# Cross-attention and a quantized feed-forward on one core: scores in row halves, maxima 1,024 columns at once

## The edit

- The scores: each head has 48 rows of its own (8 channels by 6 terms), one head of two in rows 0 to 47 of `qkx` and the other in rows 64 to 111; the zero blocks of `kx` and their clearing are gone. The first scores of a unit are two 256-column matmuls, not one of 512, and the instructions of first and second scores alternate, each time on the other row half.
- The maxima: one DVE reduction covers two PSUM banks (1,024 columns). All 32 columns of a pair are turned by one fp32 matmul in unit 9; ACT copies the high part in unit 10 and DVE takes the rest; one store and two loads carry them. Before, three DVE operations, two turns, one ACT copy, one store and one load did this for each of two batches.
- Q and K are projected by halves of a head (four matmuls with 64 output rows), so that the rotation needs no shuffle of rows; POOL does two products of 512 columns and two sums of 256.
- LayerNorm: sums and scales of all pairs are taken ahead of the steps, in three groups. From pair 4 on POOL makes `xn`, and in all pairs it makes `f_xn` and `xq_all`; before, ACT made the first two and DVE the third.
- The first scores run 8 units ahead, not 4, on four PSUM banks, not three. Q/K, V, the turned maxima and Wo share one bank. `o_raw` is copied at once. The weights are rounded in steps 1 to 4, not -2 to 1. The loops are unrolled.

```diff
+ROWS = HC * TERMS
+MROWS = 2
+HALF_C = HC // 2
+QK_ROWS = 2 * HEADS * HALF_C
...
+AT_QK, AT_V, AT_MT, AT_WO = 0, 7, 9, 13
 AT_PV = (8, 11, 13, 15)
 AT_PV_LATE = (2, 3, 5, 6)
...
+AT_BIAS, AT_O_COPY, AT_V_COPY, AT_M_HI = 2, 7, 8, 10
+AT_M_LO, AT_RDEN, AT_X1 = 10, 11, 14
+AT_STATS2, AT_ABSMAX2 = (0, 2), (8, 10, 12)
...
+LN_GROUPS = ((0, 1), (1, 4), (4, PAIRS))
+ACT_XN = 4
+WEIGHT_STEPS = (1, 2, 3, 4)
...
+                    heads = qk_scr[slot].rearrange("(z g e f) j h t -> e (f j h) (z g) t", z=2, g=G, e=2)
                     for e in range(2):
-                        half = ROWS // 2
-                        sp.dma_start(kx[half * e:half * e + half, slot, :, :, e, :].rearrange("r b h t -> r (b h) t"),
-                                     k_scr[slot][:, :, e].rearrange("b h c j t -> (c j) (b h) t")
+                        sp.dma_start(qkx[64 * e:64 * e + ROWS, slot].rearrange("r z g t -> r (z g) t"), heads[e]
                                      ).then_inc(qkx_loaded[slot], 16)
...
+                    p, slot = i + 1, (s + 1) % SLOTS
+                    sp.wait_ge(S["m_lo_done"], p + 1)
+                    sp.dma_start(m_scr[p % 2].rearrange("r m t -> m r t"), m_parts[:, :, :]).then_inc(S["m_stored"], 16)
+                    sp.wait_ge(S["m_stored"], 16 * (p + 1))
+                    for e in range(2):
+                        sp.dma_start(qkx[64 * e + ROWS:64 * e + ROWS + MROWS, slot, 0].rearrange("r g t -> r (g t)"),
+                                     m_scr[p % 2, :, UNITS * e:UNITS * e + UNITS].rearrange("r m t -> r (m t)")
+                                     ).then_inc(m_loaded[p % 2], 16)
...
+                    sp.dma_start(qk_scr[s][:, 0:2], parts[:, s, 0:2]).then_inc(S["parts_stored"], 16)
+                    q, k = slice(0, QK_ROWS), slice(QK_ROWS, 2 * QK_ROWS)
+                    for rows, own, high in ((q, 2, 4), (k, 4, 2)):
+                        sp.dma_start(qk_scr[s][rows, own:own + 2], parts[rows, s, 1:3]
                                      ).then_inc(S["parts_stored"], 16)
-                if live(i + 1):
-                    store_maxima(i + 1, 1)
-                    load_maxima(i + 1, (s + 1) % SLOTS, 1)
+                        sp.dma_start(qk_scr[s][rows, high:high + 2],
+                                     parts[rows, s, 0:1].broadcast_to([QK_ROWS, 2, 2, T])
+                                     ).then_inc(S["parts_stored"], 16)
...
-            def clear_kx(slot):
-                nc.gpsimd.memset(kx[:, slot].rearrange("p b h e t -> p (b h e t)").bitcast(F32), 0.0
-                                 ).then_inc(S["kx_cleared"], 1)
...
+                    nc.gpsimd.tensor_scalar(f_xn[:, :], x_all[:, i - 3, :], f_rstd[:, :], f_shift[:, :], ALU.mult, ALU.add
+                                            ).then_inc(S["g_norm"], 1)
...
+                    nc.gpsimd.tensor_tensor(qk_cos[:].rearrange("p h t -> p (h t)"), lin, cos_t, ALU.mult
+                                            ).then_inc(S["cos_done"], 1)
+                    nc.gpsimd.tensor_tensor(qk_sin[:].rearrange("p h t -> p (h t)"), lin, sin_t, ALU.mult
+                                            ).then_inc(S["sin_done"], 1)
+                    pool.wait_ge(S["sin_done"], p + 1)
+                    for h in range(2):
+                        nc.gpsimd.tensor_tensor(qk_rot[:, h, :], qk_cos[:, h, :], qk_sin[:, 1 - h, :], ALU.add
+                                                ).then_inc(S["rotated"], 1)
...
+                    nc.gpsimd.tensor_scalar(xn[:, p % SLOTS, :], x_all[:, p, :], mean_var[:, p, 0:1], rstd[:, p:p + 1],
+                                            ALU.subtract, ALU.mult).then_inc(S["xn_pool"], 1)
...
+                    nc.gpsimd.tensor_scalar(xq_all[:, i - 3, :], f_xn[:, :], -ROUND, 1.0, ALU.add, ALU.mult
+                                            ).then_inc(S["g_quant"], 1)
...
+                    if u == AT_O_COPY and live(i - 1):
+                        if i - 1 >= SLOTS:
+                            act.wait_ge(S["o_normed"], i - SLOTS)
                         act.wait_ge(S["pv_done"], 2 * i)
...
+                        nc.scalar.copy(o_raw[:, (s - 1) % SLOTS, :], psum[:, OB, :]).then_inc(S["o_copied"], 1)
...
+                    if u == AT_M_HI and live(i + 1):
+                        p = i + 1
+                        if p >= 1:
+                            act.wait_ge(S["m_stored"], 16 * p)
+                        act.wait_ge(S["mt_ready"], p + 1)
+                        nc.scalar.copy(m_parts[:, 0, :], psum[0:2 * UNITS, MB, 0:P]).then_inc(S["m_hi_done"], 1)
...
+                    d, v = 1 + (u + AHEAD) // UNITS, (u + AHEAD) % UNITS
+                    g, e = u // 2, u % 2
+                    p1, g1, e1 = i + d, v // 2, 1 - v % 2
                     if live(i):
-
                         n = UNITS * i + u
-                        if u % 8 == 0:
-                            pe.wait_ge(m_loaded[b], 16 * (i + 1))
-                        if positive(n - 1):
+                        if u == 0:
+                            pe.wait_ge(m_loaded[i % 2], 32 * (i // 2 + 1))
+                        if n >= 2:
                             pe.wait_ge(S["exp_done"], n - 1)
+                    if live(p1):
+                        if v == 0:
+                            pe.wait_ge(qkx_loaded[p1 % SLOTS], 32 * (p1 // SLOTS + 1))
+                        if v % 2 == 0 and G * p1 + g1 >= 2:
+                            pe.wait_ge(S["max_done"], G * p1 + g1 - 1)
+
+
+                    for k in range(ST):
+                        if live(i):
+                            mm2 = mm(psum[:, S2 + e, T * k:T * k + T],
+                                     qkx[64 * e:64 * e + ROWS + MROWS, s, 1, g, P * k:P * k + P],
+                                     qkx[64 * e:64 * e + ROWS + MROWS, s, 0, g, :], start=True, stop=True)
+                            if k == ST - 1:
+                                mm2.then_inc(S["s2_ready"], 1)
+                        if live(p1):
+                            mm1 = mm(psum[:, S1 + 2 * (g1 % 2) + e1, T * k:T * k + T],
+                                     qkx[64 * e1:64 * e1 + ROWS, p1 % SLOTS, 0, g1, P * k:P * k + P],
+                                     qkx[64 * e1:64 * e1 + ROWS, p1 % SLOTS, 1, g1, :], start=True, stop=True)
+                            if k == ST - 1:
+                                mm1.then_inc(S["s1_ready"], 1)
...
+                        for h in range(2):
+                            mm(psum[0:QK_ROWS, MB, T * h:T * h + T], wq_half[h], xn[:, p % SLOTS, :],
+                               start=True, stop=True)
+                            last = mm(psum[QK_ROWS:2 * QK_ROWS, MB, T * h:T * h + T], wk_half[h],
+                                      ctx_t[:, p % SLOTS, :], start=True, stop=True)
+                        last.then_inc(S["qk_ready"], 1)
...
-                            last = mm(psum[:, S2 + u % 2, T * k:T * k + T],
-                                      kx[0:ROWS + MROWS, s, b, hp, e, P * k:P * k + P],
-                                      qx[0:ROWS + MROWS, s, b, hp, :], start=True, stop=True)
-                        last.then_inc(S["s2_ready"], 1)
-                    d, v = 1 + (u + AHEAD) // UNITS, (u + AHEAD) % UNITS
-                    if live(i + d):
-
-                        slot, b1, hp1, k1 = (s + d) % SLOTS, v // 8, v % HP, (v // HP) % ST
-                        n = UNITS * (i + d) + v
-                        if v == 0:
-                            pe.wait_ge(qkx_loaded[slot], 48 * (q + (s + d) // SLOTS + 1))
-                        if positive(n - 2):
-                            pe.wait_ge(S["max_done"], n - 2)
-                        mm(psum[:, S1 + (s + d + v) % 3, :], qx[0:ROWS, slot, b1, hp1, P * k1:P * k1 + P],
-                           kx[0:ROWS, slot, b1, hp1].rearrange("r e t -> r (e t)"),
-                           start=True, stop=True).then_inc(S["s1_ready"], 1)
...
+                    if u == AT_MT and live(i + 1):
+                        p = i + 1
+                        if p == 0:
+                            pe.wait_ge(S["ident_f_loaded"], 16)
+                        pe.wait_ge(S["v_copied"], 2 * upto(i + 3))
+                        if not live(i + 2):
+                            pe.wait_ge(S["x1_done"], upto(i - 2))
+                        pe.wait_ge(S["max_done"], G * (p + 1))
+                        mm(psum[0:2 * UNITS, MB, 0:P], mx[:, p % SLOTS].rearrange("p e g k -> p (e g k)"), ident_f[:, :],
+                           start=True, stop=True).then_inc(S["mt_ready"], 1)
...
+            def norm_stats(g):
+                first, last = LN_GROUPS[g]
+                dve.wait_ge(S[("x_first", "x_next", "x_rest")[g]], 16)
+                for p in range(first, last):
+                    nc.vector.bn_stats(bn_raw[:, p, :], x_all[:, p, :]).then_inc(S["stats_raw"], 1)
+                for p in range(first, last):
+                    dve.wait_ge(S["stats_raw"], p + 1)
```

(133 more changed lines are left out.)

488 lines of the change are left out of this document (186 added, 302 removed).

## The computation

```python
# x, ctx: (32, 64, 256) fp32; 8 heads of 8 channels; T = 256
def xattn(x, c):                          # channels are rows, positions are columns
    q, k, v = (split_heads(W @ inp + b) for W, inp, b in ((Wq, x, bq), (Wk, c, bk), (Wv, c, bv)))
    q, k = rotary(q), rotary(k)           # rot = [-t[..., half:], t[..., :half]] within a head
    p = softmax(q @ k.T / sqrt(8), axis=-1)
    return Wo @ merge(p @ v) + bo
x = x + xattn(layernorm(x), ctx)
h = silu(bitlinear(ln(x), w1)) * bitlinear(ln(x), w3)     # 8-bit activations, ternary weights
x = x + bitlinear(h, w2)                  # 256 -> 704 -> 256
```

## The kernel as it stood

| what | value |
|---|---|
| time, median of 3 | 385.05 us |
| span of the profiled execution | 384.5 us, 8,405 instructions |
| busy PE / DVE / ACT / POOL | 305.4 (79%) / 312.4 (81%) / 231.2 (60%) / 217.7 (57%) us |
| POOL, 128x512 products of the rotation (3 a step) | 1,264 to 1,270 ns each |
| POOL, 128x256 round of `f_xn` (line 403) | 479 ns |
| DVE, maximum over 256 columns (line 780) | 402 ns |
| ACT, `xn` and `f_xn` (lines 476, 466), one each a step | 609 and 602 ns |
| ACT, two bias additions, two V copies (lines 483, 497) | 483 and 269 ns each |
| ACT, copy of 128x256 `o_raw` (lines 460, 463) | 366 to 372 ns |
| first 45 us of the span | PE busy 16.5, DVE 24.4, POOL 33.4 us |
| from 300 us to the end (85 us, nearly all feed-forward) | PE busy 63.8, DVE 52.2, ACT 49.1 us |

### Profiler output for the unedited kernel

How to read it: one execution, slowest core, us unless ns; L and a number is a source line. 1 busy time by engine, 2 the same in 40 slices (tenths; PEclk the granted TensorE clock), 3 DMA queues, 4 the chain that set the end, 5 groups by cost and what they waited for, 6 DMA issues and landing times. The chain is left out here.

```text
span 384.5 us, 8405 instructions
## 1 busy us (share of the span) xinstructions
PE 305.4 (79%) x2404; PEld 145.1 (38%) x2404; DVE 312.4 (81%) x717; ACT 231.2 (60%) x499; POOL 217.7 (57%) x287
## 2 busy tenths in 40 slices
PE   2046687899989888898888989897979871799984
PEld 1032243354433443343343444343424330465552
DVE  4257979998899999999999999997859226689991
ACT  2110165687677676767767776775847862477761
POOL 6939947556585574858556585854112225255551
PEclk9999589999999999999999999999989997689995
DMA  8982652436356363535646363544611110001111
GB/s 282 270 193 85 138 139 85 100 88 129 102 114 163 92 161 95 126 108 106 161 92 151 102 126 109 106 132 98 137 36 34 34 31 29 2 28 54 41 44 55
DMA packets 68461, 40.13 MB, mean 104 GB/s; under 512 B 8372, under 2 KB 65748, under 8 KB 68436
## 3 DMA queue, kind: packets, MB, share of 16 engines
q1 hardware_dynamic: 66196, 37.21, 39.0%
q10 hardware_dynamic: 2240, 2.62, 2.7%
HBM read 24.35 MB, written 15.20 MB: 103 GB/s over the span
## 5 line engine op out<-in xcount | busy, mean ns | idle before, releaser
L721 DVE TENSOR_REDUCE mx<-psum 128x2 f32<-128x512 f32 x256 | 168.9, 678 | 15.5 <-PE psum L598 14.5
L453 ACT ACTIVATE probs<-psum 128x512 f32<-128x512 f32 x256 | 143.3, 597 | 48.3 <-PE psum L585 47.9
L598 PE MATMUL psum<-kx,qx 96*128 96x512 bf16 x256 | 100.6, 399 | 10.3 <-DMA kx<-k_scr 5.8
L585 PE MATMUL psum<-qx,kx 100*128 100x256 bf16 x512 | 99.1, 277 | 3.0 <-ACT probs L453 1.5
L551 PE MATMUL psum<-probs,vx 128*32 128x256 f32 x1024 | 81.6, 393 | 0.7 <-ACT o_raw L460 0.7
L585 PEld LDWEIGHTS psum<-qx,kx 100*128 100x128 bf16 x512 | 39.0, 98 | 63.6 <-ACT probs L453 27.7
L390 POOL TENSOR_TENSOR o_norm<-o_raw,r_den 128x512 f32<-128x512 f32 x16 | 20.3, 1270 | 33.2 <-DMA r_den<-r_scr 33.1
L551 PEld LDWEIGHTS psum<-probs,vx 128*32 128x32 f32 x1024 | 20.5, 108 | 39.2 <-issue 36.9
L598 PEld LDWEIGHTS psum<-kx,qx 96*128 96x128 bf16 x256 | 25.2, 99 | 23.7 <-DVE mx L721 12.1
L488 ACT COPY m_rows<-psum 16x256 bf16<-16x256 bf16 x32 | 11.6, 361 | 37.2 <-PE psum L560 37.2
L346 POOL TENSOR_SCALAR var_eps<-mean_var 128x1 f32<-128x1 f32 x16 | 3.1, 191 | 54.5 <-DVE mean_var L733 34.0
(11 more groups left out here) (80 smaller groups left out, 459.5 us busy)
## 6 DMA issues: line engine op xcount, KB each, us to landing
qx<-q_scr SPq DMA_DIRECT2D x16, 384.0 KB, 4.4
kx<-k_scr SPq DMA_DIRECT2D x32, 192.0 KB, 5.1
r_den<-r_scr SPq DMA_DIRECT2D x16, 256.0 KB
q_scr<-parts SPq DMA_DIRECT2D x16, 192.0 KB, 2.1
k_scr<-parts SPq DMA_DIRECT2D x16, 192.0 KB, 2.2
ctx_t<-in_ctx SPq DMA_DIRECT2D x16, 128.0 KB, 2.1
q_scr<-parts SPq DMA_DIRECT2D x16, 128.0 KB, 2.1
k_scr<-parts SPq DMA_DIRECT2D x16, 128.0 KB, 2.1
```

The lines of the kernel that those rows point to most:

```text
L453: nc.scalar.activation(probs[:, (2 * s + b) % SLOTS, hp, e].rearrange("p k t -> p (k t)"), psum[:, S2 + u % 2, :], ACT.Exp, scale=float(HC ...
L585: last = mm(psum[:, S2 + u % 2, T * k:T * k + T], kx[0:ROWS + MROWS, s, b, hp, e, P * k:P * k + P], qx[0:ROWS + MROWS, s, b, hp, :], start ...
L598: mm(psum[:, S1 + (s + d + v) % 3, :], qx[0:ROWS, slot, b1, hp1, P * k1:P * k1 + P], kx[0:ROWS, slot, b1, hp1].rearrange("r e t -> r (e t) ...
L721: nc.vector.tensor_reduce(mx[:, b, HP * k + hp, :], psum[:, S1 + (s + d + v) % 3, :].rearrange("p (e t) -> p e t", e=2), axis=AX.X, op=ALU ...
```

## Timing with the edit

Change in run time: +12.2%.

The kernel after takes 433.15 us (median of 4 runs, 430.44 to 434.19), against 385.01 us before in the same comparison: a ratio of 1.122 (95% interval 1.116 to 1.128), 12% slower. The prediction was 350 us, range 328 to 374.

What follows compares the result with a forecast made beforehand. VectorE was taken to bound the 16 attention steps before, and afterwards probably the maxima's loop, 14.5 to 15 us a step: 2 us less in each, 32 us, plus perhaps 3 us at the start, giving 350 us, range 328 to 374.

Steps and rivals of the forecast that it cites:

- VectorE sets the pace: In the 16 attention steps before the change, VectorE was taken to set the pace, busy 48.4 of 50 us.
- The costs on the engines: Busy time forecast per attention step: VectorE 12.2 us, from 16.1; GpSimd about 11.6 us; ScalarE near 11.4 us.
- With overlapping row halves the scores should give back some 3 us: TensorE in each attention step: 15.0 us before, some 3 us less if the scores' row halves overlap.
- What then ends last is probably a loop: Next pair's maxima, turned in unit 10, stored, loaded and landed before its first unit: about 14.5 to 15 us a step.
- The strongest way to the other side: Attention steps: halves don't overlap, half projections and weight loads add, maxima loop closes late; 17.3 us a step, about 395 us.

## Review

### Why the prediction was wrong

**The main cause.** The change took load off engines that did not decide alone, and let a loop of transfers close that had not closed before: between 100 and 250 us of the kernel before the trace shows no wait of TensorE for the transfer of Q and K, and in the kernel after TensorE stands still in unit 8 of every step between 60 and 325 us, for 3.4 to 6.3 us. In the kernel after, the first scores of a pair start in unit 8 of a step instead of unit 12, so the pair's Q and K must have landed by then; their load is issued last in a circle: unit 8, maxima turned and split (4.3 us at the fallen clock), maxima stored and loaded, five stores of parts, their landing, the load with 7.1 us. SyncE does all this in order, and it takes 20.0 us once around, as long as a step in the steady part. With the first scores reading the previous pair's Q and K, so that TensorE needs no landed transfer in unit 8, the kernel took 394.3 us instead of 433.15: 38.9 us, the bulk of the 48 lost (a kernel for measuring only, since its maxima belong to the wrong pair). That the expected gain did not come even then has one more reason: a second circle of about 17 us, through the load of the denominators; the chain of waits shows one like it in the kernel before. With the denominators loaded first on top, the time was 374.7 us, 2.9% under the kernel before; with them loaded first alone it was 434.7 us.

**"VectorE sets the pace."** This is the first step that failed: the prediction priced the step by its busiest engine. VectorE was busy for 97% of the steps before, but not alone in closing them. With half of each maximum left out of the kernel before, VectorE fell to 78% and the time from 385.3 to 383.1 us, where 335 to 350 us were expected if VectorE alone set the pace. The chain of waits before went around in 17.3 us, with a steady step of 17.0, through two landings of about 3 and 6 us, SyncE's issues and 3 us of GpSimd; it was there to be read, and the busy times don't show it: the DMA engines were busy for half of the time. That this circle held the kernel before was read, not tested by a run that opens it.

**The costs on the engines.** On VectorE right: 1.23 us was forecast for a maximum over 1,024 columns, and 1,215 ns measured; VectorE's work shrank to 11.7 us a step (116.6 us in the ten steps between 100 and 300 us), with 12.2 forecast. Two figures ahead of the sum were read loosely, and nothing rests on them: sixteen times 678 ns are 10.8 us, not 10.5 (which is the busy time of a step), and ScalarE had 11.9 us a step, not 11.4. GpSimd was priced too low: 12.9 us a step measured (0.7 of them rounding of weights), with 11.6 forecast; its new `xn` took 1,222 ns where some 0.5 us was taken for each new operation.

**"With overlapping row halves the scores should give back some 3 us."** Right at full clock. Two units of both scores took 0.54 us in the kernel after (133.49 to 134.03 us), 0.27 each, where one took 0.44 before (202.22 to 202.66 us): 2.7 us in a step of 16. The Trainium skill, "TensorEngine Tiling (Array Packing)", section "Key Properties", says that tiles can run weight loads and matmuls in parallel; the trace agrees: at 133.49 us a matmul starts on each half.

**"What then ends last is probably a loop", that of the maxima, 14.5 to 15 us.** The kind was right, the loop was wrong. Its transfers took about what was forecast, 4.5 us: in one round 4.3 us from the store's issue to the second scores (229.61 to 233.94 us), with 2.3 us to the store's landing, its slowest, and 1.7 us to the load's. TensorE waited 2.5 us in all for the maxima between 100 and 300 us. But the sum, 14.5 to 15 us a step, gave the stores of the parts and the load of Q and K no place, though these stand behind the maxima in SyncE's order and unit 8 waits for them; with them the round took 20.0 us. The move of the first scores from 4 to 8 units ahead was listed and never priced.

**The clock.** It wasn't in the sum. The trace shows the granted clock at 0.50 from the standstill of 4.7 us to about 7 us after it. With 80 matmuls that nobody reads in place of the standstill the clock was 0.99 over 100 to 250 us and the time 418.6 us instead of 433.15: the fallen clock cost some 15 us of the 48. They are not added to the 38.9 us of the wait, since taking the wait away also raised the granted clock (0.91 between 100 and 250 us, where the kernel after had 0.77). The Trainium skill, "TensorE: Matmul & The Clock Gate", section "HAM oscillation — how this bites in real kernels", describes this course, a wait for a transfer in each round of a loop that lowers the clock for the work behind it; the traces agree.

**The strongest way to the other side.** It was named as halves that don't overlap, at 395 us. The halves do overlap. A loop did close late, as the other part of that sentence had it, but another than that of the maxima, and by 3 us a step more than before, not 0.6; that was enough for 433. The chance of 0.88 for faster rested on one stretch of busy times.

**What stays open.** No run opened the loop with the right maxima kept, as by issuing the parts' stores ahead of the maxima's, so whether the change can gain at all in a correct kernel is not shown. What 8 units ahead cost without the rest of the change was not isolated: with the first scores 4 units ahead again, and the turned maxima in unit 13 for that reason, the kernel took 420.6 us, since 16 KB of denominators, which VectorE needs ahead of the pair's last maxima, then landed only 4.9 us after their issue. Nor was it tried whether loading the denominators first helps the kernel before, or what the 4.1 us at the start would be without the early load of the constant rows, which the chain of waits blames.

### What to carry to other kernels

Before pricing a change by the busiest engine, follow the chain of waits once around the steady loop and write down its period; if it is as long as the step, taking work from an engine outside it gains little: here 0.6%, from an engine that was busy 97% of the time. Whoever makes work start earlier moves a deadline as well: look up what issues the data's transfer, what stands in front of it in that queue, and how long it takes to land. A wait that leaves TensorE idle in each round can cost more than itself: here a standstill of 4.7 us was followed by some 7 us of work at the lower clock.

### What the hardware showed that was not expected

- Useless work made the kernel faster: 80 matmuls more in a step, some 15 us less in all; the granted clock between 100 and 250 us was 0.99 and not 0.77.
- Transfers issued behind large ones landed late. Behind 768 KB the 256 KB of denominators took 8.2 us, and behind both a gather of 16 KB took 4.9 us; a 16 KB store of the maxima, issued by itself, took 1.4 us.
- On GpSimd the same 128x256 elements of `x_all` cost 553 ns as multiply and add (`f_xn`) and 1,222 ns as subtract and multiply (`xn`), each with two operands that are one column. Which of the differences makes it was not tried.
